# The mask of nodes without edges: from a POOL multiply and a DVE add to four masked adds on DVE

## The chip, the cores and the metric

The kernel runs on one core of a Trainium2 chip. Its engines are PE (TensorE, matrix products and transposes), DVE (VectorE), ACT (ScalarE), POOL (GpSimd) and SP (SyncE, which here only issues DMAs). They run side by side and meet at semaphores. The metric is the device time of one execution in microseconds (us). Before the change the median of 3 runs is 3056.82 us (3053.96 to 3057.07).

## The reference, cut to what matters

A graph layer, a mixer and a gated feed-forward layer act on 6250 nodes with 256 channels and 100000 edges. The part that the change touches is the message of a node: the sum of its weighted incoming values, or, for a node without incoming edges, its own value `V`.

```python
agg = jax.ops.segment_sum(w[:, :, None] * V[src], dst, num_segments=N)
deg = jax.ops.segment_sum(jnp.ones((src.shape[0],), jnp.float32), dst, num_segments=N)
msgs = jnp.where(deg[:, None, None] > 0, agg, V)
out = msgs.reshape(N, H * D) @ Wo + bo
```

The kernel holds the sums unnormalised (`sums`), their denominators beside them, and a column `none` that is 1 for a node without edges and else 0. So the message is `sums / denominator + none * V`.

## The kernel before, in words

The program is a row of stages, each a block that all engines leave together before the next begins: projection, tiles, scores, softmax, aggregation, nodes, routing, experts. The change lies in `stage_nodes` alone.

Nodes lie in 49 blocks of 128 (the partitions). `stage_nodes` takes them in 13 quads of four blocks; the last quad (12) has one block. A quad is a tile of 128 partitions x 4 x 256. The work on a quad is spread over several slots, so that in slot s of a steady stretch PE turns the messages of quad s, multiplies quad s by `Wo`, mixes quad s-1, transposes quad s-2 and computes the hidden layer of quad s-3. Each engine has its own program order, written by hand.

- SP: per slot the load of `v` (the nodes' own values) for quad s+1 (L1195), the three loads of `xnt`, `xn` and `x` for quad s+1 (L1202 to L1205), and the store of quad s-2 (L1228). The three loads wait until the y of quad s-1 is scaled (`y_scaled`, set by POOL's L1261).
- POOL: in slot s `prepare_rest(s)`, which adds `bo` to `xn` (L1251) and `beta` to `x` (L1252) once the loads of quad s are there; `prepare_v(s+1)`, which multiplies `v` by the mask (L1244); `scale(s-1)`, which multiplies y by `gamma` (L1258) and adds x (L1261).
- DVE: in slot s `messages(s)`, which divides the sums (L1363) and adds the masked `v` (L1367); `graph_moments(s-1)` (L1373, statistics on L1349 and L1352); `second_moments(s-2)` (L1392, statistics); a copy of logits (L1407); `graph_norm(s-1)` (L1356 and four TENSOR_SCALAR on L1381, after which POOL may scale); `second_norm(s-2)` (L1356 and four on L1400); and a read of logits (L1412), which waits for PE.
- PE: `turn_messages(s)` (transposes of `v`, L1448, which wait for `msg_ready`), hidden chunks 0 and 1 of quad s-3 (L1487), `graph(s)` (L1462), `mixer(s-1)` (L1472), hidden chunks 2 to 5, logits (L1498), their collection (L1507), `turn_x2(s-2)` (L1448) and hidden chunks 6 and 7.
- ACT: copies out of the transposes' banks (L1279), Gelu (L1291), square roots (L1297).

`v`, `x`, `xn`, `y` and `out` have two buffers each, by the parity of the quad.

Of the kernel before, what the change touches and what calls it, by code (L numbers as in the profile page):

```python
# [10 lines left out]
ALU = mybir.AluOpType  # L11
# [3 lines left out]
P = 128  # L15
C = 256
# [3 lines left out]
QUAD = 4  # L20
# [1108 lines left out]
NQ = NBLK // QUAD  # L1129
# [3 lines left out]
def stage_nodes(nc, A, M, R):  # L1133


    with ExitStack() as ctx:
# [9 lines left out]
        none = sb("n_none", [P, NBLK])  # L1146
        v = sb("n_v", [P, 2, QUAD, C])
# [6 lines left out]
        out = sb("n_out", [P, 2, QUAD, 2 * C])  # L1154
# [16 lines left out]
        v_in = [sem(f"n_v_in{w}") for w in range(2)]  # L1171
        rest_in = [sem(f"n_rest_in{w}") for w in range(2)]
        stored = [sem(f"n_stored{w}") for w in range(2)]
        names = ("den_steps bias_ready v_ready xn_ready x_ready scaled msg_ready y_done y_sum y_normed y_scaled "
                 "x1_ready x2_ready mv0_ready mv1_ready std0_ready std1_ready g_steps s_steps swap_done swap_copied h_done gelu_done low_done "
                 "high_done l_copied l_done z_read padded gate_in folded rest_set")
        S = {n: sem("n_" + n) for n in names.split()}
        sums = M["sums"]
        HALF_C = HC // 2
        full = lambda q: min(QUAD, RBLK - q * QUAD)  # L1180
# [51 lines left out]
        @block.gpsimd  # L1232
        def _(pool):
            pool.wait_ge(fixed_in, 80)
            nc.gpsimd.tensor_tensor(beta[:], beta[:], bout[:], ALU.add).then_inc(S["bias_ready"], 1)
            pool.wait_ge(S["bias_ready"], 1)

            pool.wait_ge(S["den_steps"], 3)

            def prepare_v(q):  # L1240

                w, n = q % 2, full(q)
                pool.wait_ge(v_in[w], (q // 2 + 1) * 16)
                nc.gpsimd.tensor_tensor(v[:, w, 0:n], v[:, w, 0:n], none[:, q * QUAD:q * QUAD + n, None].broadcast_to(  # L1244
                    [P, n, C]), ALU.mult).then_inc(S["v_ready"], 1)

            def prepare_rest(q):
                w, n = q % 2, full(q)
                over = lambda t: t[:, None, :].broadcast_to([P, n, C])
                pool.wait_ge(rest_in[w], (q // 2 + 1) * 48)  # L1250
                nc.gpsimd.tensor_tensor(xn[:, w, 0:n], xn[:, w, 0:n], over(bo), ALU.add).then_inc(S["xn_ready"], 1)  # L1251
                nc.gpsimd.tensor_tensor(x[:, w, 0:n], x[:, w, 0:n], over(beta), ALU.add).then_inc(S["x_ready"], 1)  # L1252

            def scale(q):
                w, n = q % 2, full(q)
                over = lambda t: t[:, None, :].broadcast_to([P, n, C])
                pool.wait_ge(S["y_normed"], q + 1)
                nc.gpsimd.tensor_tensor(y[:, w, 0:n], y[:, w, 0:n], over(gamma), ALU.mult).then_inc(S["y_scaled"], 1)  # L1258
                pool.wait_ge(S["y_scaled"], q * 2 + 1)
                pool.wait_ge(S["x_ready"], q + 1)  # L1260
                nc.gpsimd.tensor_tensor(y[:, w, 0:n], y[:, w, 0:n], x[:, w, 0:n], ALU.add).then_inc(S["y_scaled"], 1)  # L1261

            prepare_v(0)
            for s in range(NQ + 1):
                if s < NQ:
                    prepare_rest(s)
                if s + 1 < NQ:
                    prepare_v(s + 1)
                if s >= 1:
                    scale(s - 1)  # L1270

# [55 lines left out]
        def _(dve):  # L1327
# [31 lines left out]
            def messages(q):  # L1359
                w, n = q % 2, full(q)  # L1360
                at = sums[:, q * QUAD:q * QUAD + n, 0:C]
                part = at.rearrange("p b (h d) -> p b h d", d=D)
                nc.vector.tensor_tensor(part, part, rden[:, q * QUAD:q * QUAD + n, :, None].broadcast_to([P, n, H, D]),  # L1363
                                        ALU.mult).then_inc(S["scaled"], 1)
                dve.wait_ge(S["scaled"], q + 1)
                dve.wait_ge(S["v_ready"], q + 1)
                nc.vector.tensor_tensor(v[:, w, 0:n], v[:, w, 0:n], at, ALU.add).then_inc(S["msg_ready"], 1)  # L1367

            def graph_moments(q):
                w, n = q % 2, full(q)  # L1370
# [44 lines left out]
            for s in range(NQ + 4):  # L1415
                if s < NQ:
                    messages(s)
                if 0 <= s - 1 < NQ:
                    graph_moments(s - 1)
                if 0 <= s - 2 < NQ:  # L1420
                    second_moments(s - 2)
                if s >= 4:
                    copy_logits(s - 4)
                if 0 <= s - 1 < NQ:
                    graph_norm(s - 1)
                if 0 <= s - 2 < NQ:
                    second_norm(s - 2)
                if s >= 4:
                    read_logits(s - 4)
# [456 lines left out]
def build(nc, A, out, dbg=None):  # L1886
# [5 lines left out]
    with ExitStack() as ctx:  # L1892
# [9 lines left out]
        with ExitStack() as edge_part:  # L1902
            sbe = lambda name, shape, dt=F32: edge_part.enter_context(nc.sbuf_tensor(name, shape, dt))
            M["src"] = sbe("src", [P, TS_ROWS + 2, TS_COLS])
            M["local"] = sbe("local", [P, TS_ROWS, TS_COLS])
            M["segment"] = sbe("segment", [TS_ROWS, TS_COLS * P])
            M["scores"] = sbe("scores", [P, TS_ROWS, TS_COLS * H])
            with ExitStack() as queries:
                M["q3"] = queries.enter_context(nc.sbuf_tensor("q3", [P, NBLK, 3, C], BF16))
                with ExitStack() as project:  # L1910
                    sbp = lambda name, shape, dt=F32: project.enter_context(nc.sbuf_tensor(name, shape, dt))
                    M["wcat"] = sbp("wcat", [P, KC, WCAT])
                    M["bias"] = sbp("bias", [P, 3 * C])
                    stage_weights(nc, A, M, R)
                    stage_project(nc, A, M, R)
                stage_tiles(nc, A, M, R)
                stage_scores(nc, A, M, R)
            M["z"] = sbe("z", [P, KC, C])
            stage_softmax(nc, A, M, R)
            M["sums"] = sbe("sums", [P, NBLK, AGG])  # L1920
            stage_aggregate(nc, A, M, R)
            stage_nodes(nc, A, M, R)
            if dbg is not None:
                dbg(nc, M, R)
# [40 lines left out]
```

## Time and profile before

| | |
|---|---|
| median of 3 runs | 3056.82 us |
| the profiled execution's own time | 3055.86 us |
| its span | 3054.1 us |
| PE busy in the span | 2447.4 us, 80% |
| DVE busy | 1983.5 us, 65% |
| POOL busy | 1719.0 us, 56% |
| ACT busy | 900.2 us, 29% |

The profile is of one execution; 1.8 us of its time lie outside the span. A busy share is a mean over all stages. `stage_nodes` begins at 2212.89 us of the span with the load of `v` and ends at about 2573.3 us with the last read of logits, so it is some 360 us long.

### The profile page before, as it was taken

How to read it: one execution, taken by the hardware profiler on the slowest of the kernel's cores; microseconds unless marked ns; L12 is line 12 of the kernel's file. 1: busy time of each engine (PE TensorE's matmuls, PEld its weight loads, DVE VectorE, ACT ScalarE, POOL GpSimd, SP SyncE). 2: the span in 40 equal slices, each digit the busy share in tenths (PEclk: the TensorE clock that was granted, in tenths of full speed). 3: DMA queues.
4: the chain of work that ended last, by engine and by line, in shares of the span. 5: the costliest groups of instructions: out<-in, count | busy, mean ns of one | idle time of the engine just before them, and what ended most of it. 6: DMA issues, size and time to landing. Idle time of an engine off the chain costs nothing. (4 is left out here: it accounts for less than half of the span.)

```text
span 3054.1 us, 47941 instructions
## 1 busy us (share of the span) xinstructions
PE 2447.4 (80%) x10956; PEld 1430.9 (47%) x10957; DVE 1983.5 (65%) x3229; ACT 900.2 (29%) x2863; POOL 1719.0 (56%) x1674
## 2 busy tenths in 40 slices
PE   7999948888888888888527776777469997799997
PEld 4555523333333333333315555555345553566664
DVE  6777757788777887877668778778567763210111
ACT  2333310000000000000137777677324443122221
POOL 1222237777777777777448887888655440423222
PEclk9999965555555555555559999899779998899999
DMA  2222239999999999999815555555344323211111
GB/s 95 86 86 86 86 93 302 297 305 297 302 299 300 297 306 299 299 300 302 188 56 191 186 183 178 188 178 188 87 156 137 115 95 125 74 45 60 55 47 26
DMA packets 284158, 533.84 MB, mean 175 GB/s; under 512 B 35634, under 2 KB 184758, under 8 KB 277339
## 3 DMA queue, kind: packets, MB, share of 16 engines
q1 hardware_dynamic: 206091, 292.34, 28.2%
q0 software_dynamic: 77760, 241.07, 27.0%
q8 instruction: 18, 0.29, 0.0%
q14 instruction: 17, 0.14, 0.0%
q10 hardware_dynamic: 272, 0.00, 0.0%
HBM read 405.59 MB, written 128.63 MB: 175 GB/s over the span
## 5 line engine op out<-in xcount | busy, mean ns | idle before, releaser
L691 POOL DMA_INDIRECT s_kv<-kv_d,s_index x832 | 791.8, 952 | 279.8 <-issue 232.6
L753 PE MATMUL s_q_ps<-q,s_is_dst 128*128 x2496 | 684.6, 413 | 200.3 <-DVE s_key L729 189.0
L1119 PE MATMUL a_sum_ps<-a_w,a_is_dst 128*128 128x260 f32 x1664 | 434.9, 419 | 182.2 <-POOL a_w L1045 99.9
L1119 PEld LDWEIGHTS a_sum_ps<-a_w,a_is_dst 128*128 128x128 f32 x1664 | 336.6, 208 | 280.3 <-DVE a_odd_sums L1084 111.8
L1012 ACT ACTIVATE a_w<-a_v,a_ex 128x64 f32<-128x64 f32 x1664 | 407.8, 333 | 98.6 <-PE a_sum_ps L1119 72.7
L753 PEld LDWEIGHTS s_q_ps<-q,s_is_dst 128*128 128x128 bf16 x2496 | 240.1, 123 | 332.2 <-issue 217.3
L725 DVE TENSOR_TENSOR s_key<-s_kv,s_rel_ps 128x1024 f32<-128x1024 f32 x208 | 253.0, 1216 | 214.7 <-issue 87.2
L758 PEld LDWEIGHTS s_rel_ps<-rel,s_is_kind 64*128 64x128 bf16 x2496 | 150.6, 114 | 338.4 <-issue 338.4
L1026 POOL DMA_INDIRECT a_v<-kv_d,a_index x212 | 231.1, 1090 | 97.5 <-POOL a_w L1045 44.2
L758 PE MATMUL s_rel_ps<-rel,s_is_kind 64*128 64x64 bf16 x2496 | 281.1, 236 | 0.0
L734 DVE TENSOR_REDUCE s_part<-s_key 128x16 f32<-128x1024 f32 x208 | 253.8, 1220 | 14.3
L655 ACT ACTIVATE s_index<-src 128x4 int32 (+1 forms) x208 | 42.4, 205 | 742.0 <-DMA s_kv<-kv_d,s_index 706.3
L729 DVE TENSOR_TENSOR s_key<-s_key,s_q_ps 128x1024 f32<-128x1024 f32 x208 | 253.8, 1220 | 7.2
L1825 DVE TENSOR_TENSOR e_y<-e_y_ps,bd 128x256 f32<-128x256 f32 x56 | 23.6, 421 | 360.5 <-PE e_y_ps L1867 360.5
L1084 DVE TENSOR_TENSOR sums<-sums,a_sum_ps 128x260 f32 x416 | 173.4, 417 | 119.3 <-PE a_sum_ps L1119 102.7
L1043 POOL TENSOR_TENSOR a_w<-a_v,a_ex 128x1024 f32<-128x1024 f32 x104 | 198.0, 1903 | 10.7 <-PE a_sum_ps L1119 3.9
L1759 POOL DMA_INDIRECT e_x<-x_d,e_index x56 | 53.7, 959 | 261.7 <-DVE e_res L1831 242.8
L1867 PE MATMUL e_y_ps<-wd,e_ht 128*128 x896 | 197.1, 381 | 2.3 <-ACT e_ht L1798 1.0
L1853 PE MATMUL e_h_ps<-e_x2t,w 128*128 128x512 f32 x448 | 196.0, 596 | 2.5 <-ACT e_x2t L1795 2.5
L1070 DVE TENSOR_TENSOR a_is_dst<-col,local 128x1024 f32<-128x1024 f32 x104 | 187.4, 1803 | 13.0 <-issue 13.0
L1867 PEld LDWEIGHTS e_y_ps<-wd,e_ht 128*128 128x128 f32 x896 | 169.1, 190 | 28.6 <-issue 6.1
L1487 PE MATMUL h_h_ps<-n_x2t,w 128*128 128x512 f32 (+1 forms) x416 | 179.7, 576 | 1.5 <-ACT h_ht L1291 1.5
(301 smaller groups left out, 3068.2 us busy)
## 6 DMA issues: line engine op xcount, KB each, us to landing
v_d<-s_kv SPq DMA_DIRECT2D x156, 512.0 KB, 5.8
a_v<-v_d SPq DMA_DIRECT2D x52, 1024.0 KB, 4.8
s_local<-local_d SPq DMA_DIRECT2D x106, 256.0 KB
a_v<-v_d SPq DMA_DIRECT2D x52, 512.0 KB
s_kind<-type_d SPq DMA_DIRECT2D x212, 64.0 KB
s_kv<-kv_d,s_index POOLq DMA_INDIRECT x832
kv_d<-pkv SPq DMA_DIRECT2D x50, 256.0 KB, 2.0
x_d<-n_out SPq DMA_DIRECT2D x12, 1024.0 KB, 8.7
```

Of the source, the lines that this page charges most:

```text
L691: nc.gpsimd.indirect_dma_start(out=kv[:, g * GROUP + b, 0:C if last else 2 * C], out_offset=None, in_=R["kv"].rearrange("n (a c) -> (n a) ...
L725: nc.vector.tensor_tensor(by_head(key[:, b]), by_head(kv[:, g * GROUP:(g + 1) * GROUP, 0:C]), rel_ps[b][:, 0:GROUP, None, :].broadcast_to( ...
L729: nc.vector.tensor_tensor(key[:, b], key[:, b], q_ps[b][:], ALU.mult).then_inc(S["qr_free"], 1)
L734: nc.vector.tensor_reduce(part[:, h, b * GROUP:(b + 1) * GROUP, :].rearrange("p u h -> p (u h)"), key[:, b].rearrange("p u (h d) -> p (u h ...
L753: nc.tensor.matmul(q_ps[b][:, u, :], is_dst[:, h, e], M["q3"][:, bass.ds(regs[g * GROUP + u], 1), j, :] .rearrange("p a c -> p (a c)"), st ...
L758: ins = nc.tensor.matmul(rel_ps[b][:, u, :], is_kind[half, h, u * P:(u + 1) * P], M["rel3"][half, j, :], start=(j == 0), stop=(j == 2))
L1012: ins = nc.scalar.activation(w[:, h, u, hd * D:(hd + 1) * D], v[:, h, u, hd * D:(hd + 1) * D], ACT.Copy, scale=ex[:, h, u, hd:hd + 1])
L1026: nc.gpsimd.indirect_dma_start(out=v[:, 1, GROUP + b, :], out_offset=None, in_=R["kv"].rearrange("n (a c) -> (n a) c", a=2), in_offset=bas ...
L1043: nc.gpsimd.tensor_tensor(heads(w[:, h, mine, 0:C]), heads(v[:, h, mine, :]), ex[:, h, mine, :, None].broadcast_to([P, GROUP, H, D]), ALU. ...
L1119: ins = nc.tensor.matmul(sum_ps[u][:], is_dst[:, h, u, :], w[:, h, u, :], start=True, stop=True)
L1853: ins = nc.tensor.matmul(h_ps[c % 4][:], M["w1"][:, k, c * P:(c + 1) * P], x2t[:, w, :, k * P:(k + 1) * P], start=(k == 0), stop=(k == KC ...
L1867: ins = nc.tensor.matmul(y_ps[:, b, :], ht[:, w, c, b * P:(b + 1) * P], M["wd"][:, bass.ds(regs[b], 1), c, :].rearrange("p a n -> p (a n)" ...
```

## The change

The POOL multiply (`prepare_v`) and its semaphore are gone. DVE now waits for the load of `v` itself, and in place of one add over the whole quad it issues one SCALAR_TENSOR_TENSOR for each block: `v = v * none + sums`, with the mask as the scalar of a partition.

```diff
-        names = ("den_steps bias_ready v_ready xn_ready x_ready scaled msg_ready y_done y_sum y_normed y_scaled "
+        names = ("den_steps bias_ready xn_ready x_ready scaled msg_ready y_done y_sum y_normed y_scaled "
...
-            pool.wait_ge(S["den_steps"], 3)
-
-            def prepare_v(q):
-
-                w, n = q % 2, full(q)
-                pool.wait_ge(v_in[w], (q // 2 + 1) * 16)
-                nc.gpsimd.tensor_tensor(v[:, w, 0:n], v[:, w, 0:n], none[:, q * QUAD:q * QUAD + n, None].broadcast_to(
-                    [P, n, C]), ALU.mult).then_inc(S["v_ready"], 1)
-
...
-            prepare_v(0)
             for s in range(NQ + 1):
                 if s < NQ:
                     prepare_rest(s)
-                if s + 1 < NQ:
-                    prepare_v(s + 1)
                 if s >= 1:
                     scale(s - 1)
...
                 dve.wait_ge(S["scaled"], q + 1)
-                dve.wait_ge(S["v_ready"], q + 1)
-                nc.vector.tensor_tensor(v[:, w, 0:n], v[:, w, 0:n], at, ALU.add).then_inc(S["msg_ready"], 1)
+                dve.wait_ge(v_in[w], (q // 2 + 1) * 16)
+                for b in range(n):
+                    k = q * QUAD + b
+                    ins = nc.vector.scalar_tensor_tensor(out=v[:, w, b, :], in0=v[:, w, b, :], scalar=none[:, k:k + 1],
+                                                         in1=sums[:, k, 0:C], op0=ALU.mult, op1=ALU.add)
+                ins.then_inc(S["msg_ready"], 1)
```

POOL's order in a steady slot, before; the adds of L1251 and L1252 are those of `prepare_rest`, and the y rows are `scale`:

```order
L1251 TENSOR_TENSOR n_xn<-n_xn,n_bo 128x1024
L1252 TENSOR_TENSOR n_x<-n_x,n_beta 128x1024
L1244 TENSOR_TENSOR n_v<-n_v,n_none 128x1024
L1258 TENSOR_TENSOR n_y<-n_y,n_gamma 128x1024
L1261 TENSOR_TENSOR n_y<-n_y,n_x 128x1024
```

And after, with the first row of the next slot (lines L1242, L1243, L1249 and L1252 of the changed kernel are L1251, L1252, L1258 and L1261 of the kernel before):

```order
L1242 TENSOR_TENSOR n_xn<-n_xn,n_bo 128x1024
L1243 TENSOR_TENSOR n_x<-n_x,n_beta 128x1024
L1249 TENSOR_TENSOR n_y<-n_y,n_gamma 128x1024
L1252 TENSOR_TENSOR n_y<-n_y,n_x 128x1024
L1242 TENSOR_TENSOR n_xn<-n_xn,n_bo 128x1024
```

One POOL instruction of a quad's width has gone from each slot; the other four stand as they stood.

DVE's order at the messages of a steady slot, before:

```order
L1412 TENSOR_TENSOR logits<-h_z_ps,h_bg 128x32
L1363 TENSOR_TENSOR sums<-sums,n_rden 128x4x256
L1367 TENSOR_TENSOR n_v<-n_v,sums 128x1024
L1373 TENSOR_TENSOR n_y<-n_y_ps,n_xn 128x1024
L1349 BN_STATS n_stats<-n_y 128x6 x4
```

And after (L1404, L1351, L1365 and L1337 are L1412, L1363, L1373 and L1349 of before):

```order
L1404 TENSOR_TENSOR logits<-h_z_ps,h_bg 128x32
L1351 TENSOR_TENSOR sums<-sums,n_rden 128x4x256
L1357 SCALAR_TENSOR_TENSOR n_v<-n_v,n_none,sums 128x256 x4
L1365 TENSOR_TENSOR n_y<-n_y_ps,n_xn 128x1024
L1337 BN_STATS n_stats<-n_y 128x6 x4
```

One instruction over 1024 elements has become four over 256 in the same place. PE, ACT and SP keep their order.

## Rows read from the trace of the kernel before

**Rows 1.** Waits, 2215 to 2575 us: total us, times, longest us
```profile
POOL r_number L1595 <- POOLq L1136: 38.3, 1, 38.3
...
DVE n_v L1367 <- POOL n_v L1244: 22.5, 3, 8.8
...
PE n_swap_ps L1448 <- DVE n_v L1367: 11.0, 7, 6.7
```

**Rows 2.** Timeline of PE, slot 9: start us, us, instructions, idle before
```profile
2422.35 3.60 PE L1487 MATMUL h_h_ps<-n_x2t,w 128*128 128x512 f32 x8
2426.29 1.09 PE L1448 MATMUL n_swap_ps<-ident,n_v 128*128 128x128 f32 x8 [0.34 <-DVE n_v L1367]
...
2431.85 3.62 PE L1462 MATMUL n_y_ps<-n_wo,n_turned 128*128 128x256 f32 x16
```

**Rows 3.** Timeline of DVE, slot 9 and the start of slot 10
```profile
2421.73 1.22 DVE L1363 TENSOR_TENSOR sums<-sums,n_rden 128x1024 f32<-128x1024 f32 x1
2422.98 3.25 DVE L1367 TENSOR_TENSOR n_v<-n_v,sums 128x1024 f32<-128x1024 f32 x1
...
2427.40 1.41 DVE L1349 BATCH_NORM_STATS2 n_stats<-n_y 128x6 f32<-128x256 f32 x4
...
2436.10 5.53 DVE L1400 TENSOR_SCALAR n_out<-n_out,n_mv,n_rstd 128x256 f32<-128x256 f32 x4
...
2447.92 1.22 DVE L1363 TENSOR_TENSOR sums<-sums,n_rden 128x1024 f32<-128x1024 f32 x1
```

**Rows 4.** Timeline of POOL, slot 9 and the start of slot 10
```profile
2422.74 2.42 POOL L1251 TENSOR_TENSOR n_xn<-n_xn,n_bo 128x1024 f32<-128x1024 f32 x1 [8.09 <-DMA n_x<-in_x]
2425.11 3.34 POOL L1252 TENSOR_TENSOR n_x<-n_x,n_beta 128x1024 f32<-128x1024 f32 x1
2428.41 1.89 POOL L1244 TENSOR_TENSOR n_v<-n_v,n_none 128x1024 f32<-128x1024 f32 x1
2436.06 2.35 POOL L1258 TENSOR_TENSOR n_y<-n_y,n_gamma 128x1024 f32<-128x1024 f32 x1 [5.76 <-DVE n_y L1381]
2438.49 2.34 POOL L1261 TENSOR_TENSOR n_y<-n_y,n_x 128x1024 f32<-128x1024 f32 x1
2448.45 2.89 POOL L1251 TENSOR_TENSOR n_xn<-n_xn,n_bo 128x1024 f32<-128x1024 f32 x1 [7.62 <-DMA n_x<-in_x]
```

**Rows 5.** Timelines: DVE and PE in slot 5, DVE in slot 11
```profile
2318.81 1.23 DVE L1367 TENSOR_TENSOR n_v<-n_v,sums 128x1024 f32<-128x1024 f32 x1
...
2321.61 1.04 PE L1448 MATMUL n_swap_ps<-ident,n_v 128*128 128x128 f32 x8
...
2475.35 1.22 DVE L1367 TENSOR_TENSOR n_v<-n_v,sums 128x1024 f32<-128x1024 f32 x1
```

**Rows 6.** L1400 alone, slot 8, first and then later blocks: ns min/median/max, starts
```profile
L1400 DVE TENSOR_SCALAR n_out<-n_out,n_mv,n_rstd x1: 2458/2458/2458, 2409.9 to 2409.9; 128x256 f32<-128x256 f32 x1
...
L1400 DVE TENSOR_SCALAR n_out<-n_out,n_mv,n_rstd x3: 400/402/2505, 2412.3 to 2415.0; 128x256 f32<-128x256 f32 x3
```

**Rows 7.** The experts' SCALAR_TENSOR_TENSOR, line L1831: ns min/median/max, starts
```profile
L1831 DVE SCALAR_TENSOR_TENSOR e_res<-e_y,weight,e_x x56: 483/485/486, 2654.8 to 3036.9; 128x256 f32<-128x256 f32 x56
```

**Rows 8.** Timelines of DVE, POOL and PE, slots 2 and 3
```profile
2242.45 3.33 DVE L1381 TENSOR_SCALAR n_y<-n_y,n_mv,n_rstd 128x256 f32<-128x256 f32 x4
...
2256.24 1.38 DVE L1381 TENSOR_SCALAR n_y<-n_y,n_mv,n_rstd 128x256 f32<-128x256 f32 x4
...
2260.21 2.35 POOL L1251 TENSOR_TENSOR n_xn<-n_xn,n_bo 128x1024 f32<-128x1024 f32 x1 [7.80 <-DMA n_x<-in_x]
...
2250.25 1.42 PE L1448 MATMUL n_swap_ps<-ident,n_v 128*128 128x128 f32 x8 [2.67 <-DVE n_v L1367]
2252.34 6.35 PE L1462 MATMUL n_y_ps<-n_wo,n_turned 128*128 128x256 f32 x16 [0.67 <-ACT n_turned L1279]
...
2270.14 1.97 PE L1448 MATMUL n_swap_ps<-ident,n_v 128*128 128x128 f32 x8 [6.66 <-DVE n_v L1367]
```

**Rows 9.** One microsecond of PE in slot 2: length, busy, instructions, granted clock, DMA share, GB/s
```profile
2251.00:2252.00 1.00, 0.67 (x4) 0.50 0.00 0
```

## The prediction
> **What bounds the kernel now.** I read the waits of the nodes stage first. POOL's first routing instruction waits 38.3 us for the end of the stage [rows 1]: the stages follow one another, so a microsecond lost or won in the nodes stage is one of the whole. PE waits for the message add (L1367) 11.0 us in 7 waits; DVE waits for the POOL multiply (L1244) 22.5 us in 3 waits, all in the first slots, where quads are not yet prepared ahead [rows 1].
>
> Next the timelines of a steady slot, PE first. In slot 9 its hidden chunks end at 2425.95, it waits 0.34 for the messages and turns them at 2426.29 [rows 2]. From there to the next slot's L1363, which DVE starts when PE has collected the logits, are 2447.92 - 2426.29 = 21.63 [rows 2, 3]; nothing else holds PE there. So a slot is 21.63 plus the time T-to-turn from the start T of L1363 to PE's turn: 4.56 in slot 9, and 2321.61 - (2318.81 - 1.25) = 4.05 in slot 5, where PE did not wait at all [rows 2, 3, 5] (1.25 is the distance of L1363 and L1367). Slots 6 to 10 are like slot 9, slots 5 and 11 like slot 5 (L1367 takes 1.2 there against 3.25) [rows 3, 5].
>
> Why 3.25? POOL's timeline beside DVE's tells it. L1251 runs until 2425.16; L1367 starts at 2422.98 and ends at 2426.23, 1.07 behind L1251's end. L1252, next on POOL, takes 3.34 where the others take about 2.35, one message add more [rows 3, 4]. So the two engines take turns by whole instructions: each waits for the other's current one, then the other goes. L1400 shows what that does to four short instructions: its first, beside L1258, took 2458 ns, the second, beside L1261, 2505, the last two 400 [rows 6]; four took 5.53 [rows 3]. POOL got in between two DVE instructions that stood directly behind one another.
>
> The row is told by a rule of the Trainium skill, SBUF — State Buffer, section "Who interferes with whom": a DVE instruction with two SBUF inputs contends with a GpSimd instruction that reads SBUF, and the later one is blocked until the earlier is done. The trace agrees for TENSOR_TENSOR (the 1.07 above). It has no SCALAR_TENSOR_TENSOR beside a POOL instruction; by the rule it too would wait, without the rule it might cost only its own time, which is a rival below.
>
> **Step 1, POOL's multiply goes.** 12 instructions of 1.89 and one smaller on POOL [rows 4]. In steady slots L1244 ends at 2430.30, long before quad s+1 needs it, and POOL is then idle for 5.76 until L1258 [rows 4]: worth 0 on the path. L1392, which was slowed beside L1244, gets faster, but DVE waits for the square root behind it, 0 again.
>
> **Step 2, four masked adds in place of one.** Their own work: 4 x 485 ns = 1.94 by the experts' row of the same shape [rows 7] is above, 1.41 by four statistics of 256 elements back to back [rows 3] below; I take 1.6, against 1.23. More important is what stands beside them. Bounds for the four: 1.4 if POOL stops none, 8.9 if each waits for a POOL instruction of 2.35 first (4 x 2.35 less the head start of the first). But only L1251 and L1252 are there. Both still come: L1251 starts 1.01 behind T in slot 9, 0.53 in slot 10 [rows 3, 4], as its load is issued when L1261 is done (2440.83) and lands 7.6 later [rows 4], and all this hangs on PE's turn of the same slot, so it moves along with T.
>
> A steady slot after: L1363 holds POOL back until T + 1.1; L1251 runs to T + 3.45; the first masked add, 0.3; L1252 to T + 6.1; then the other three, 1.1. The messages end at T + 7.2, the four took 5.9, near L1400's 5.53, the nearest row. T-to-turn is 7.25, against 4.56 and 4.05: +2.7 in each of slots 6 to 10 and +3.2 in slots 5 and 11 (there L1367 was just ahead of L1251; of four adds three still stand behind it). 5 x 2.7 + 2 x 3.2 = +19.9. Slot 12 has one block and its loads are early: 0.
>
> Beside it stands a second rule, VectorE: DVE Perf Modes, section "The TRN2 errata — SBUF-src ops pay a fixed extra latency per instruction": its tensor_tensor formula, elements + 151 cycles at 0.96 GHz, gives an estimate of 1.22 for one add over 1024, as the trace has it, and 1.70 for four over 256. By that the sum would be higher by 7 x 0.1.
>
> **Step 3, PE's clock.** PE then waits 7.25 - 4.2 = 3.0 in each of seven slots. In slot 2 a wait of 2.67 was followed by the lower level, 1.2 GHz (granted clock 0.50) [rows 8, 9]: the turn took 1.42 and `graph` 6.35, where slot 9 has 1.09 and 3.62 [rows 2], so the price was 3.1. After 0.34 in slot 9 nothing was lost [rows 2]. So each slot pays between 0 and 3.1. The wait of 3.0 is nearest the 2.67, but two things take from the full price: in slot 2 a second gap of 0.67 followed within 2 us [rows 8], where a later slot has hidden chunks; and matmuls that run slower delay T, not the start of POOL's adds as much, so that up to 1 us of the next wait is given back. I take half, 1.5 a slot: +10.5 (ends 0 and +21.7).
>
> **Step 4, the first slots.** Messages 0 and 1 lose their wait for POOL, but PE starts only when its weights are there, at 2230: 0. Slot 2: the norm took 3.33 with L1244 beside it against 1.38 undisturbed [rows 8] and will end some 1.4 earlier, but then the four adds meet L1258 and L1261 and take 5.9, where the one add before waited for L1258 alone and ended at 2250.2 (PE's turn, just behind it): the turn at 2250.25 becomes about 2251.5. Slot 3: DVE's wait for L1244 goes, up to -6.7 [rows 1]. But y is scaled 2 us earlier, so L1251 comes at about 2258.2 instead of 2260.21, into the norms, which start 1.3 later than 2256.24 [rows 8]. Before, they had just finished. Now eight of them take turns with four POOL instructions, 2258.2 + 4 x 2.35 + 3 x 0.2 = 2268.2; the last norms end near 2269.1, L1363 adds 1.25, four undisturbed adds 1.6: turn at 2272.0 instead of 2270.14. I take +1.7 (ends -6.7 and +4). This also moves slot 5's loads 0.7 ahead of its T, so that the collision of step 2 begins there.
>
> **Sum.** 19.9 + 10.5 + 1.7 = +32.1, on the profiled execution's own 3055.86 (span 3054.1): 3088. The median of the runs is 1.0 above the profiled one, which I leave.
>
> **Rivals.**
> - The clock doesn't fall. For it: in these slots PE is busy right up to the wait and right behind it, while slot 2 has a second gap. Against it: the clock fell behind the 2.67 of slot 2 [rows 8, 9]. Sum 19.9 + 1.7: 3077.
> - The four adds hold POOL off until all are done, so that they wait once, for L1251. Against it: L1400's two long pieces [rows 6]. Messages end at T + 1.1 + 2.35 + 1.6 = T + 5.05, turn at 5.1: 5 x 0.55 + 2 x 1.05 = +4.9, start about 0, a wait of 0.9 costs no clock: 3061.
> - On the other side: a SCALAR_TENSOR_TENSOR does not wait for POOL at all. For it: its 483 to 486 ns never vary [rows 7], though POOL stands mostly idle there. Against it: TENSOR_TENSOR with its two SBUF inputs waits. Messages then end at T + 1.25 + 1.6, before PE wants them: -0.5 in slots 6 to 10, -2.6. In the start, slot 2's messages end at about 2247.3, and PE was free at 2250.25 - 2.67 = 2247.58 [rows 8], so its wait and the lower clock behind it go; the norms of slot 3 stay ahead of L1251, and its adds wait only for the load of `v`, issued 2 us earlier than before: the turn at about 2261 instead of 2270.14, -9.1. Sum -11.7: 3044. It decides as soon as the adds need under 2.8 beside L1251.
>
> **How the numbers follow.** What can be told from no change here is about 0.2%, 6 us. Forecast as worked out, between one lower and one fuller price of the clock, 3079 to 3100: 0.62. Clock stays: 0.15. Waits once: 0.08. Does not wait: 0.12. Else 0.03. Faster takes the last rival, 0.12; same most of the one before, 0.05; slower 0.83. The range from 3062 to 3102 leaves out the last rival and half of "waits once" with a tail above, about 0.2.
>
> **What would show it.** In the changed profile the masked adds (L1357) should have a few pieces of some 2.4 to 2.8 us, near two in a slot, and a median near 0.4 to 0.5; PE's wait for them should be some 3 us in slots 5 to 11, some 20 to 25 in total with the start; PE's granted clock should fall to 0.50 behind several of these. DVE's wait for POOL's multiply is gone, and POOL loses 12 x 1.89 and a smaller piece, 24, of busy time. The prediction is wrong in step 2 if all masked adds take under 0.6; in step 3 if PE waits 3 us and keeps its clock; in step 4 if slot 3's turn comes before 2268.

## The result, and the profile after

The changed kernel takes 3082.54 us (median of 7 runs, 3080.51 to 3085.28) against 3056.56 us of the kernel before (8 runs, 3052.78 to 3061.27). The ratio is 1.0086, with a 95% interval from 1.0075 to 1.0097: slower by 26.0 us. The forecast was 3088, with a range from 3062 to 3102.

| | before | after |
|---|---|---|
| profiled execution, its span | 3055.86, 3054.1 us | 3091.52, 3089.3 us |
| nodes stage, from its load of `v` to POOL's first instruction of the routing | 360.9 us | 388.7 us |
| slots 5 to 11, T of slot 5 to T of slot 12 | 182.17 us | 209.25 us |
| DVE busy | 1983.5 us | 1996.4 us |
| POOL busy | 1719.0 us | 1690.4 us |

T is, as in the prediction, the start of DVE's division of the sums (L1363, in after L1351). The profiled execution of after is the longest one on record of that kernel, and its nodes stage starts 5.85 us later than before's, because of earlier stages that the change does not touch. So stages and slots are compared here, not spans: the stage grew by 27.8 us, near the 26.0 of the timed runs.

The waits of the nodes stage (who waits for whom: total us, times, longest us) have shifted. PE waits over twice as long for the messages as before [rows 1], and one wait for the second norm has come up. DVE's wait for POOL's multiply is gone; in its place DVE waits 12.9 once for a load of `v`, in the start, where PE does not yet want the messages. The rows of PE:

```profile
PE n_swap_ps L1440 <- DVE n_v L1357: 24.1, 9, 3.2
...
PE n_swap_ps L1440 <- DVE n_out L1392: 5.3, 1, 5.3
```

Slot 6 on DVE, then on POOL (start us, us, engine and line, operation, instructions; in brackets the idle time before). These rows answer to [rows 3, 4]:

```profile
2354.40 1.22 DVE L1351 TENSOR_TENSOR sums<-sums,n_rden 128x1024 f32<-128x1024 f32 x1
2355.65 5.74 DVE L1357 SCALAR_TENSOR_TENSOR n_v<-n_v,n_none,sums 128x256 f32<-128x256 f32 x4
2361.31 1.21 DVE L1365 TENSOR_TENSOR n_y<-n_y_ps,n_xn 128x1024 f32<-128x1024 f32 x1
...
2354.85 2.97 POOL L1242 TENSOR_TENSOR n_xn<-n_xn,n_bo 128x1024 f32<-128x1024 f32 x1 [7.53 <-DMA n_x<-in_x]
2357.79 2.53 POOL L1243 TENSOR_TENSOR n_x<-n_x,n_beta 128x1024 f32<-128x1024 f32 x1
```

The first masked add starts at 2355.7, while L1242 runs, and ends 0.3 behind it, after 2.45 us. POOL's L1243 comes next, and the second masked add, whose recorded start is 2358.0, stands until that has ended:

```profile
L1357 DVE SCALAR_TENSOR_TENSOR n_v<-n_v,n_none,sums x1: 2452/2452/2452, 2355.7 to 2355.7; 128x256 f32<-128x256 f32 x1
...
L1357 DVE SCALAR_TENSOR_TENSOR n_v<-n_v,n_none,sums x3: 472/473/2565, 2358.0 to 2360.9; 128x256 f32<-128x256 f32 x3
```

(one line's durations in ns, min/median/max, and starts: the first block, then the other three). Two pieces of about 2.5, two of 0.47. In slot 4, where POOL stands still beside them, the same four take 1.67:

```profile
2294.24 1.67 DVE L1357 SCALAR_TENSOR_TENSOR n_v<-n_v,n_none,sums 128x256 f32<-128x256 f32 x4
```

PE in the same slot 6, and in slot 7. Its turn of the messages is now 7.04 behind T (2361.44 - 2354.40), where it was 4.56 and 4.05 [rows 2, 3, 5]:

```profile
2361.44 1.09 PE L1440 MATMUL n_swap_ps<-ident,n_v 128*128 128x128 f32 x8 [2.82 <-DVE n_v L1357]
2362.37 1.88 PE L1479 MATMUL h_h_ps<-n_x2t,w 128*128 128x512 f32 x4
...
2390.10 1.72 PE L1440 MATMUL n_swap_ps<-ident,n_v 128*128 128x128 f32 x8 [2.82 <-DVE n_v L1357]
2391.62 2.98 PE L1479 MATMUL h_h_ps<-n_x2t,w 128*128 128x512 f32 x4
```

The wait is the same, and yet the turn takes 1.72 instead of 1.09 and the four hidden matmuls behind it 2.98 instead of 1.88. The six microseconds behind each wait, slots 5 to 11, say why (stretch, its length, PE's busy time and instructions, granted clock, DMA share, GB/s):

```profile
2331.00:2337.00 6.00, 5.86 (x21) 0.72 0.00 1
2361.00:2367.00 6.00, 5.56 (x24) 1.00 0.00 0
2390.00:2396.00 6.00, 5.90 (x21) 0.72 0.00 0
2420.00:2426.00 6.00, 5.56 (x21) 0.72 0.00 0
2451.00:2457.00 6.00, 6.00 (x22) 0.72 0.02 4
2481.00:2487.00 6.00, 5.73 (x21) 0.72 0.01 3
2511.70:2517.70 6.00, 5.97 (x26) 1.00 0.01 3
```

The granted clock stays at its full level (1.00, 2.4 GHz) in slots 6 and 11; in the other five it is at the lower one (0.50, 1.2 GHz) for a part of the six microseconds, which gives the mean of 0.72. At 0.72 these 6 us do the work of 4.3: 1.7 us are lost. The distances from T to T, which were 25.62 in slots 5 and 11 and 26.18 in slots 6 to 10, are 30.30, 28.67, 30.34, 30.35, 30.47, 30.30 and 28.82: the two slots without a fall are about 1.6 shorter than the five with one.

### The profile page after: what moved, and what is told of

It is laid out like the page before. It is cut to its first block and busy times, and to the rows that moved or that the text cites. A ratio compares the mean times of both kernels' runs of the same rounds, so it can differ in the third digit from the quotient of the medians.

```text
span 3089.3 us, 47964 instructions
## 1 busy us (share of the span) xinstructions
PE 2466.2 (80%) x10956; PEld 1441.4 (47%) x10957; DVE 1996.4 (65%) x3265; ACT 900.6 (29%) x2863; POOL 1690.4 (55%) x1661
## 3 DMA queue, kind: packets, MB, share of 16 engines
q1 hardware_dynamic: 206091, 292.34, 27.8%
## 5 line engine op out<-in xcount | busy, mean ns | idle before, releaser
L1119 PE MATMUL a_sum_ps<-a_w,a_is_dst 128*128 128x260 f32 x1664 | 441.6, 424 | 179.7 <-POOL a_w L1045 101.7
L1479 PE MATMUL h_h_ps<-n_x2t,w 128*128 128x512 f32 (+1 forms) x416 | 186.7, 594 | 1.5 <-ACT h_ht L1279 1.5
L1859 PEld LDWEIGHTS e_y_ps<-wd,e_ht 128*128 128x128 f32 x896 | 169.1, 190 | 28.6 <-issue 6.1
```

The source lines that it names most:

```text
L1119: ins = nc.tensor.matmul(sum_ps[u][:], is_dst[:, h, u, :], w[:, h, u, :], start=True, stop=True)
L1859: ins = nc.tensor.matmul(y_ps[:, b, :], ht[:, w, c, b * P:(b + 1) * P], M["wd"][:, bass.ds(regs[b], 1), c, :].rearrange("p a n -> p (a n)" ...
```

## The experiments

All times are medians, each with the kernel before run on the same chip beside it; the ratio is to that. Lines in the rows are those of the kernel named.

### POOL's two adds wait for the messages

```diff
+                pool.wait_ge(S["msg_ready"], q + 1)
```

One line in the changed kernel's `prepare_rest`, ahead of L1242. The masked adds then run while POOL stands still.

> The changed kernel, with one wait more: POOL's two adds of a slot start only when the messages of that slot are done. Theory (POOL's adds get in between the four masked adds): the four take 1.67 us in slots 5 to 11 instead of 5.73, PE waits for them 0 there and keeps its clock, a slot is 25.6. Against the kernel before: 7 x 25.65 - 182.2 = -2.6 in slots 5 to 11, +0.7 in the start as in the changed kernel: about 3055, 27 below the changed kernel. Rival (four instructions cost their own fixed time, about 0.45 a message more): the wait changes nothing of that, the time stays within 4 us of the changed kernel's 3082.5.

Measured: 3055.30 us against 3056.52, ratio 0.9993 [0.9983, 1.0003]; the stage is 359.4 us long. DVE's timeline and POOL's in slot 6:

```profile
2345.20 1.67 DVE L1358 SCALAR_TENSOR_TENSOR n_v<-n_v,n_none,sums 128x256 f32<-128x256 f32 x4
...
2347.02 2.36 POOL L1243 TENSOR_TENSOR n_xn<-n_xn,n_bo 128x1024 f32<-128x1024 f32 x1 [10.15 <-DVE n_v L1358]
```

The whole loss is gone with one wait on POOL, which has the time: in the changed kernel it stood idle for 10.89 us behind the two adds of slot 6. Undisturbed, the four masked adds take 1.67 and PE does not wait for them, so their own work costs nothing on the path. The rival, that four instructions have a fixed price that stays whatever POOL does, falls.

### The messages one slot earlier

```diff
+            messages(0)
             for s in range(NQ + 4):
-                if s < NQ:
-                    messages(s)
...
                     second_norm(s - 2)
+                if s + 1 < NQ:
+                    messages(s + 1)
                 if s >= 4:
                     read_logits(s - 4)
```

Here nothing waits more; the adds of the changed kernel are moved to the end of DVE's slot, where DVE has been idle and POOL's adds have not begun.

> The changed kernel, with the messages of quad s+1 at the end of DVE's slot s, in the 6.2 us in which DVE waits for PE's logits and POOL is idle. Theory: the four masked adds take 1.67 in every slot from 4 on, PE does not wait for them, slots of 25.6: about 3055, as the run with the added wait. In slots 0 to 3 the order stays what it is, so the start keeps its +0.7. Rival (own fixed time of four instructions): DVE has the time there too, so this one would also gain; the two differ only in the durations, which by the rival would be near 5.7 in this place as well.

Measured: 3054.66 against 3056.52, 0.9996 [0.9986, 1.0006]; every steady slot is 25.62 long and the four take 1.67:

```profile
2335.76 1.67 DVE L1357 SCALAR_TENSOR_TENSOR n_v<-n_v,n_none,sums 128x256 f32<-128x256 f32 x4
```

This second way out of the collision, which holds POOL back nowhere, gives the same time as the first. So it is the collision that costs.

### Only the cut into four

The kernel before, with POOL's multiply kept, and its one add cut by blocks:

```diff
-                nc.vector.tensor_tensor(v[:, w, 0:n], v[:, w, 0:n], at, ALU.add).then_inc(S["msg_ready"], 1)
+                for b in range(n):
+                    ins = nc.vector.tensor_tensor(v[:, w, b, :], v[:, w, b, :], sums[:, q * QUAD + b, 0:C], ALU.add)
+                ins.then_inc(S["msg_ready"], 1)
```

> The kernel before, POOL's multiply kept; only the add of the masked v is cut into four TENSOR_TENSOR of 256 elements. Theory: each slot now has three POOL instructions that get in between (the two adds and the multiply), the messages end at T + 9.1, PE waits about 4.9 in slots 6 to 11, the clock falls in most of them: +28 of waits, +12 of clock, +3 in the start, about 3100, slower than the changed kernel. Rival 1 (the mask on DVE, or SCALAR_TENSOR_TENSOR as such, is what costs): as the kernel before, 3057. Rival 2 (four fixed times, 0.45 a message): 3057 to 3060.

Measured: 3105.55 against 3056.52, 1.0167 [1.0148, 1.0186]: worse than the changed kernel, with nothing moved to DVE. DVE's row and POOL's timeline in one slot, then PE's waits:

```profile
2446.44 7.30 DVE L1368 TENSOR_TENSOR n_v<-n_v,sums 128x256 f32<-128x256 f32 x4
...
2446.14 2.47 POOL L1251 TENSOR_TENSOR n_xn<-n_xn,n_bo 128x1024 f32<-128x1024 f32 x1 [8.04 <-DMA n_x<-in_x]
2448.57 2.52 POOL L1252 TENSOR_TENSOR n_x<-n_x,n_beta 128x1024 f32<-128x1024 f32 x1
2451.06 2.07 POOL L1244 TENSOR_TENSOR n_v<-n_v,n_none 128x1024 f32<-128x1024 f32 x1
...
PE n_swap_ps L1450 <- DVE n_v L1368: 33.0, 8, 4.5
```

Three POOL instructions stand in a row, so three of the four adds wait, 7.30 together where an undisturbed four take 1.43. The cut alone brings the loss, then. In the changed kernel, without the multiply on POOL, one instruction fewer comes between, and the four take 5.74. The kind of instruction is not the cause either: TENSOR_TENSOR does the same.

### Two long instructions instead of four short ones

The changed kernel with the mask as one TENSOR_TENSOR multiply over the quad and one add, both on DVE (the name of the new semaphore is added to the list as well):

```diff
-                for b in range(n):
...
+                nc.vector.tensor_tensor(v[:, w, 0:n], v[:, w, 0:n], none[:, q * QUAD:q * QUAD + n, None].broadcast_to(
+                    [P, n, C]), ALU.mult).then_inc(S["masked"], 1)
+                dve.wait_ge(S["masked"], q + 1)
+                nc.vector.tensor_tensor(v[:, w, 0:n], v[:, w, 0:n], at, ALU.add).then_inc(S["msg_ready"], 1)
```

> The changed kernel, with the four masked adds replaced by two TENSOR_TENSOR over the whole quad, a multiply by the mask and an add. Theory: one POOL add gets in front of each, so the wait is as before plus the second instruction's own work: the messages end at T + 8.0, PE waits 3.8, slots of 29.7 and falls of the clock of 1.7 to 3: +26 of waits, +12 of clock, +2 in the start, about 3096. Rival (fewer instructions are cheaper; four fixed times cost): between the kernel before and the changed one, 3060 to 3075.

Measured: 3091.83 against 3056.52, 1.0115 [1.0097, 1.0134]. DVE in a steady slot:

```profile
2443.51 3.26 DVE L1355 TENSOR_TENSOR n_v<-n_v,n_none 128x1024 f32<-128x1024 f32 x1
2446.80 3.25 DVE L1358 TENSOR_TENSOR n_v<-n_v,sums 128x1024 f32<-128x1024 f32 x1
```

Two instructions meet two POOL adds, and each waits for one: 3.26 and 3.25 where 1.22 is the undisturbed time [rows 5]. The rival that fewer instructions are cheaper falls: two are enough to be stopped twice, and they are longer besides.

### PE kept busy through the wait

Twenty transposes of the identity into the bank that is about to be written, ahead of PE's wait for the messages in slots 5 to 11 of the changed kernel; their results are overwritten.

```diff
+                if 5 <= q <= 11:
+                    bank = swap_bank(swap_no(q, 0))
+                    for _ in range(20):
+                        nc.tensor.transpose(bank[:, 0, 0:P], M["ident"][:], M["ident"][:])
```

> The changed kernel, with 20 transposes of the identity (2.6 us, overwritten by the messages' own) ahead of PE's wait for the messages in slots 5 to 11. They fill the 2.8 us in which PE waits; everything else stays. Theory (the 1.68 us by which slots 5, 7, 8, 9 and 10 are longer than slots 6 and 11 in the changed kernel's profile are the clock's fall): the clock stays at its higher level, all seven slots are 28.7, the time falls by 8 to about 3074. Rival (the differences between the slots come from when POOL's loads land, not from the clock): the slots still differ and the time stays at 3082, or rises if the filler delays the turn.

Measured: 3078.09 against 3058.22, 1.0062 [1.0048, 1.0076]. PE in slot 6, and its window over slots 5 to 11:

```profile
2352.55 2.35 PE L1448 MATMUL n_swap_ps<-ident 128*128 128x128 f32 x20
2355.56 1.09 PE L1440 MATMUL n_swap_ps<-ident,n_v 128*128 128x128 f32 x8 [0.66 <-DVE n_v L1357]
2356.49 1.88 PE L1483 MATMUL h_h_ps<-n_x2t,w 128*128 128x512 f32 x4
...
2319.00:2521.00 202.00, 197.28 (x880) 1.00 0.32 109
```

The granted clock is 1.00 throughout. All seven slots are now 28.68 to 28.80 long, as the two were that had no fall; T of slot 5 to T of slot 12 is 200.89 us against 209.25, so the falls cost 8.4 us. The timed loss is 19.9 us where that of the changed kernel was 26.0, so it moves the same way, by 6 where 8 was expected, but the two intervals just overlap (that of the changed kernel is 1.0075 to 1.0097); what settles it is the slots of the trace.

### The kernel before, with the same wait on POOL

```diff
+                pool.wait_ge(S["msg_ready"], q + 1)
```

The line of the first experiment, in the kernel before, its multiply kept on POOL.

> The kernel before, POOL's multiply kept, with the one wait of the run e1: POOL's two adds start only when the messages of that slot are done. Theory: the single add takes 1.23 in every slot, slots of 25.6, -2.6 in slots 5 to 11, about 0 in the start: 3054, the same as the changed kernel with that wait, so that moving the mask to DVE is by itself worth nothing within 3 us. Rival (the changed kernel with the wait is quick because POOL is relieved): this one stays at 3056.5 or above, the other is ahead by more than 3.

Measured: 3053.38 against 3058.22, 0.9987 [0.9978, 0.9995]. The collision that the kernel before had in slots 6 to 10 (3.25 for its add [rows 3]) goes as well; slot 6:

```profile
2338.65 1.23 DVE L1368 TENSOR_TENSOR n_v<-n_v,sums 128x1024 f32<-128x1024 f32 x1
```

With the wait in both, the mask on DVE (0.9993) and the mask on POOL (0.9987) can't be told apart: their intervals overlap, and in both traces T of slot 5 to T of slot 12 is 179.35 us.

### The messages ahead of the first norm

The changed kernel with `messages(s + 1)` behind DVE's copy of the logits and ahead of `graph_norm`:

```diff
+            messages(0)
             for s in range(NQ + 4):
-                if s < NQ:
-                    messages(s)
...
                     copy_logits(s - 4)
+                if s + 1 < NQ:
+                    messages(s + 1)
                 if 0 <= s - 1 < NQ:
                     graph_norm(s - 1)
```

> The changed kernel with the messages of quad s+1 in DVE's slot s, behind the copy of the logits and ahead of the first norm, where DVE waits for ACT's square root and POOL is idle, so that they also miss POOL's scaling in the first slots. Theory: slots of 25.6 as in e1 and e2; in slot 2 the four take 1.7 to 4 instead of 5.7, in slot 3 they wait for the load of v; the turn of slot 3 some 3 earlier than in the kernel before: about 3051. Rival (nothing is to be had in the start, where loads decide): 3055, as e1 and e2.

Measured: 3058.51 against 3058.22, 1.0000 [0.9991, 1.0008]; the stage is 360.2 us long. This missed the expectation and came out near its rival: the steady slots are 25.62 as they should be, but in the start the messages of quad 3 wait 4.21 us for their load, and the norms stand behind them on DVE. The wait of PE moves to the second norm:

```profile
PE n_swap_ps L1441 <- DVE n_out L1392: 14.7, 1, 14.7
```

The next version also loads `v` one quad earlier:

```diff
             load_rest(1)
+            load_v(2)
             for s in range(1, NQ + 2):
+                if s + 2 < NQ:
+                    load_v(s + 2)
                 if s + 1 < NQ:
-                    load_v(s + 1)
                     load_rest(s + 1)
```

> As e8, and SP issues the load of v one quad earlier, ahead of the other three loads. Theory: in slot 3 the messages no longer wait for v, which waited on SP behind loads that wait for the scaled y; the turn of slot 3 moves forward by another 3 to 5: about 3047. Rival: 3051, as e8, if the norms beside POOL's instructions hold PE there.

Measured: 3053.41 against 3058.22, 0.9987 [0.9978, 0.9996]; the stage is 356.8 us long. Right in direction, about half in size, and its interval overlaps that of the run before it. The load no longer holds DVE, but the second norm takes turns with POOL's instructions, as the rival has it, and took 7.31:

```profile
PE n_swap_ps L1443 <- DVE n_out L1394: 11.6, 1, 11.6
```

### POOL scales first

The last kernel with POOL's `scale(s - 1)` put ahead of `prepare_rest(s)`, to take POOL's adds out of that norm's way:

```diff
-                if s < NQ:
-                    prepare_rest(s)
                 if s >= 1:
                     scale(s - 1)
+                if s < NQ:
+                    prepare_rest(s)
```

> As e9, and POOL scales y of quad s-1 ahead of the two adds of quad s. In e9 PE waits 11.6 us in the start for the second norm, which takes turns with four POOL instructions, the two adds and then the two of the scaling. Theory: with the scaling first only two stand there, so that the wait is some 4.7 shorter: the stage 352 us instead of 356.7, about 3049 beside a kernel before of 3057. In steady slots the four pieces of the second norm now meet four POOL instructions and end at about T + 25, just ahead of PE's transposes of them. Rival (that margin of half a microsecond is not there): slots of 26 to 28, 3055 to 3065.

Measured: 3056.81 against 3056.83, 0.9998 [0.9989, 1.0007]; the stage is 362.3 us long. A miss, and not by the rival, as the steady slots stayed at 25.62. All four POOL instructions now stand behind one another beside the second norm of the start, which takes 9.55 where four undisturbed take 1.38 [rows 8]. A slot earlier `xn`, now prepared behind the scaling, is late, and PE waits 5.9 for the sum that reads it:

```profile
2263.22 9.55 DVE L1394 TENSOR_SCALAR n_out<-n_out,n_mv,n_rstd 128x256 f32<-128x256 f32 x4
...
PE n_swap_ps L1443 <- DVE n_out L1394: 10.1, 1, 10.1
...
PE n_y_ps L1457 <- DVE n_y L1367: 5.9, 1, 5.9
```

Two kernels come out ahead of the kernel before, by 0.13%: the kernel before with one wait on POOL, and the changed one with the messages ahead of the first norm and `v` loaded early. Their intervals end just under 1 (0.9995 and 0.9996), and 0.13% is less than the 0.2% that the prediction takes for what can be told from no change; their stages are shorter than before's by 2.3 and 4.1 us. The first is one line.

## Why the prediction came out as it did, step by step

**Step 1, POOL's multiply: worth nothing on the path.** Held. With the wait on POOL in both, the multiply on POOL or the mask on DVE makes no difference that can be measured. POOL's busy time fell by 28.6 and not by 24. The multiply was 24.4 of that; the rest is the balance of other instructions, among them L1243, which is shorter (2.53 against 3.34 [rows 4]) as it now stands behind one piece instead of a whole add of 1.2. That was not in the 24, and it has no effect on the time.

**Step 2, the four masked adds take turns with POOL: +19.9 said, +18.5 measured.** The order of events was the one told: the first add behind L1242, the second behind L1243, the last two in no one's way. The four took 5.74 (5.9 said) and 1.67 undisturbed (1.6 taken, 1.70 by the prediction's other estimate; four TENSOR_TENSOR took 1.43), and the median piece of the whole line is 480 ns (0.4 to 0.5 said). T-to-turn is 7.04 (7.25 said), and seven slots without a fall are 7 x 28.66 = 200.6, against 182.17 before. The Trainium skill's SBUF — State Buffer, section "Who interferes with whom", says that a DVE instruction with two SBUF inputs contends with a GpSimd instruction that reads SBUF and that the later one is blocked; the trace agrees for SCALAR_TENSOR_TENSOR, 2.45 beside L1242 against 0.47. The rival that it does not wait (3044) falls with that, and the rival that the four hold POOL off after one wait (3061) with the second piece of 2.57. PE's wait of 24.1 in total lies in the 20 to 25 that were said.

**Step 3, PE's clock: +10.5 said, +8.6 measured.** This is the term whose working missed most. PE's wait was foreseen, 3.0 said and 2.82 to 2.98 measured, and the clock did fall behind it, but the price was a mean chosen between nothing and 3.1, the same in every slot. What the trace has is another thing: the clock fell in slots 5, 7, 8, 9 and 10, each of which lost 1.6 to 1.8, and not in 6 and 11, which lost 0.2 at most. The 3.1 of slot 2 [rows 8] was not reached in any of them. In slot 2 of the kernel before the clock stood at 0.50 in all of the six microseconds from 2251 to 2257; in these five slots the same length has a mean of 0.72. Of the two things that were to take from the full price, the second did not show: the wait after a slot with a fall (2.82 in slots 6 and 8) is no shorter than after one without (2.82 in slot 7), so nothing of it is given back. That the sums are near each other is partly luck: 7 x 1.5 against 5 x 1.7. Why two of seven alike waits leave the clock alone stays open, and so does how many of them do so in the timed executions; slot 11's wait, 2.98, is no shorter than slot 9's, 2.94, and slot 6's is that of slots 7, 8 and 10, 2.82. In the five the fall came 0.3 to 1.2 behind the end of the wait, when PE was at work again. That it is the clock at all was shown by filling the wait, which took 8.4 us away. So the rival with the full clock (3077) was refuted in five slots, and was the fact in two.

**Step 4, the start: +1.7 said, +0.7 measured.** The sizes within it missed, and in slot 3 the order. Counted from the stage's start, slot 2's turn came 0.6 later (1.25 said) and slot 3's 0.8 later (1.9 said). In slot 2 the four took 5.73 beside the scaling (L1249 and L1252, in before L1258 and L1261), as told. In slot 3 the eight norms did take turns with POOL, but ended 1.1 sooner than worked out, and PE met them first where the prediction has it wait for the messages: 5.31 for the second norm, then 0.88 for the messages.

```profile
2262.73 5.52 DVE L1373 TENSOR_SCALAR n_y<-n_y,n_mv,n_rstd 128x256 f32<-128x256 f32 x4
2268.38 5.51 DVE L1392 TENSOR_SCALAR n_out<-n_out,n_mv,n_rstd 128x256 f32<-128x256 f32 x4
...
2273.94 1.97 PE L1440 MATMUL n_swap_ps<-ident,n_out 128*128 128x128 f32 x8 [5.31 <-DVE n_out L1392]
2276.79 1.97 PE L1440 MATMUL n_swap_ps<-ident,n_v 128*128 128x128 f32 x8 [0.88 <-DVE n_v L1357]
```

**The sum.** +32.1 said; the stage of the profiled execution grew by 18.5 + 8.6 + 0.7 = 27.8, and the medians by 26.0. The three terms were all too large, by 1.4, 1.9 and 1.0. The direction and the mechanism of step 2, which gives two thirds of the loss, stood; the price of the clock in a slot and the order within slot 3 did not.

## What to carry to other kernels

Not every DVE instruction is stopped by POOL. Here TENSOR_TENSOR and SCALAR_TENSOR_TENSOR with both tensors in SBUF were (3.25 for 1.22, and 5.74 for the four that take 1.67), and TENSOR_SCALAR (5.53 for 1.38); the statistics of slot 9 took their usual 1.41 beside L1252 [rows 3, 4], and the add that takes one tensor from PE's bank (`n_y_ps`) its usual 1.21:

```profile
2426.16 1.21 DVE L1373 TENSOR_TENSOR n_y<-n_y_ps,n_xn 128x1024 f32<-128x1024 f32 x1
```

For those that are, count how many of the other engine's instructions stand in a queue beside yours: each of your instructions can be stopped once, so one instruction cut into four can wait four times, and its own duration says little. Before cutting an operation, look for what runs on the other engine there, and if that has time to spare, let it wait on a semaphore; here one line on POOL took the whole loss away. A wait of some 3 us on PE may cost more than itself, so its price is read from the work behind it, slot by slot, and not as a mean.

## What was not expected of the hardware

- PE's granted clock fell behind five of seven nearly equal waits (2.82 to 2.98 us), and each fall cost about 1.7 us; with matmuls put into the wait, so that 0.66 was left, it stayed up in all seven.
- Instructions stopped in this way can grow very long: four TENSOR_SCALAR of 256 elements, 1.38 us undisturbed [rows 8], took 5.5 beside two POOL instructions [rows 3] and 9.55 beside four in a row (the run in which POOL scales first).
